# A graph network's first layer: the last source-tile groups split as 3, 2, 2, 2 instead of 3, 2, 4

**Trace summary.** How to read it: one execution, slowest core, us unless ns; L and a number is a source line. 1 busy time by engine, 2 the same in 40 slices (tenths; PEclk the granted TensorE clock), 3 DMA queues, 4 the chain that set the end, 5 groups by cost and what they waited for, 6 DMA issues and landing times. The chain is left out here.

```text
span 5449.0 us, 61236 instructions
## 1 busy us (share of the span) xinstructions
PE 3962.5 (73%) x17200; PEld 2924.0 (54%) x17200; DVE 2214.4 (41%) x5193; ACT 2484.5 (46%) x5161; POOL 1639.3 (30%) x1722
## 2 busy tenths in 40 slices
PE   0118877788799995999997999677777555555552
PEld 0106655566588884777765888444444343433332
DVE  8840111111333333333444111366666544444446
ACT  0025544456566664555555666355555322222221
POOL 1077777773000000000000000100000277777773
PEclk9998888899899998999998999788899777787776
DMA  9522332333645457899985454379999733333333
GB/s 394 243 77 84 113 92 77 95 96 101 186 146 151 150 147 190 218 229 224 223 203 151 143 145 144 94 275 345 347 346 346 264 103 103 102 103 102 101 104 97
DMA packets 849911, 933.69 MB, mean 171 GB/s; under 512 B 395129, under 2 KB 788513, under 8 KB 817906
## 3 DMA queue, kind: packets, MB, share of 16 engines
q1 hardware_dynamic: 691100, 708.67, 42.7%
q0 software_dynamic: 68640, 118.18, 7.8%
q10 hardware_dynamic: 89907, 103.65, 6.1%
HBM read 404.56 MB, written 395.56 MB: 147 GB/s over the span
## 5 line engine op out<-in xcount | busy, mean ns | idle before, releaser
L1858 POOL DMA_INDIRECT work<-rel_table,idx_rel x832 | 810.8, 975 | 1030.9 <-PEq L1864 777.8
L1872 PE MATMUL psum<-work,onehot 128*128 128x256 f32 x1664 | 602.1, 525 | 475.1 <-DMA work<-rel_table,idx_rel 336.6
L190 POOL DMA_INDIRECT count_t<-count_col,at_t x783 | 763.8, 975 | 247.5 <-issue 247.5
L1872 PEld LDWEIGHTS psum<-work,onehot 128*128 128x128 f32 x1664 | 414.5, 261 | 662.7 <-DVE work L1897 538.6
L1199 PE MATMUL psum<-hl_gcn,values_gcn 128*128 128x512 f32 x2450 | 645.3, 412 | 76.5 <-ACT values_gcn L1113 62.7
L787 PE MATMUL psum<-hl_first,values_first 128*128 128x512 f32 x2450 | 685.6, 402 | 0.0
L1848 ACT ACTIVATE onehot<-onehot,weight 128x128 f32<-128x128 f32 x832 | 265.5, 390 | 801.3 <-DVE onehot L1885 801.3
L1199 PE MATMUL psum<-hl_sage,values_sage 128*128 128x512 f32 x2450 | 588.7, 398 | 36.5 <-ACT values_sage L1113 25.4
L1897 DVE TENSOR_TENSOR work<-work,psum 128x256 f32 x832 | 350.7, 421 | 568.6 <-PE psum L1872 471.2
L1199 PE MATMUL psum<-hl_mean,values_mean 128*128 128x512 f32 x2450 | 560.2, 390 | 24.6 <-ACT values_mean L1113 23.1
L1199 PEld LDWEIGHTS psum<-hl_gcn,values_gcn 128*128 128x128 f32 x2450 | 456.4, 192 | 219.4 <-ACT values_gcn L1113 77.0
(11 more groups left out here) (296 smaller groups left out, 4684.1 us busy)
## 6 DMA issues: line engine op xcount, KB each, us to landing
rel_table<-bases_raw SPq DMA_DIRECT2D x131, 1024.0 KB
count_t<-state SPq DMA_DIRECT2D x50, 1568.0 KB, 28.6
chunk_sage<-count_t SPq DMA_DIRECT2D x225, 320.0 KB, 3.2
count_c<-chunk_gcn ACTq DMA_DIRECT2D x225, 320.0 KB
chunk_mean<-count_c SPq DMA_DIRECT2D x225, 320.0 KB, 3.1
state<-count_t SPq DMA_DIRECT2D x275, 256.0 KB, 3.0
rel_table<-stage SPq DMA_DIRECT2D x65, 1024.0 KB
rows<-by_base SPq DMA_DIRECT2D x392, 128.0 KB
```

The source lines that it names most:

```text
L190: pool.indirect_dma_start(count_t_flat, bass.IndirectOffsetOnAxis(at_t[:, col:col + 1], 0), count_col[:, col:col + 1], None).then_inc(scat ...
L1858: pool.indirect_dma_start(gathered[:, q % RING * GROUP + k, :], None, rows_dram, bass.IndirectOffsetOnAxis(idx_rel[:, pair:pair + 1], 0))\
L1872: ins = nc.tensor.matmul(products[:, slot, :], onehot[:, slot, :], gathered[:, g * GROUP + k, :], start=True, stop=True)
```

**Timings so far.**

| | us |
|---|---|
| median of 3 runs | 5442.9 |
| profiled execution | 5450.82 |
| its span | 5449.0 |
| GpSimd, scatter of the counts (L190, 783 issues) | 763.8 busy |
| TensorE, aggregation of the first layer (L787, 2450 matmuls) | 685.6 busy |
| ScalarE, conversion of the counts (L737, 650) | 390.2 busy |

**Task.**

```python
def _gnn_layer(x, row, col, W, b, g, beta):
    neigh = x[col]
    agg = segment_sum(neigh, row, n)              # row = src, col = dst
    deg = maximum(segment_sum(ones, row, n), 1)
    h = (x + agg / deg) @ W.T + b
    hn = layernorm(h) * g + beta
    return silu(hn)
```

**Modification.** The last group of four tiles becomes two groups of two, so that the first layer has 14 groups in place of 13. The last group is no longer as wide as the widest, and the assertion that asked for it goes.

```diff
-TILES0 = [4] * 10 + [3, 2, 4]
+TILES0 = [4] * 10 + [3, 2, 2, 2]
...
-            assert first_tile[NG0] == TILES and tiles[-1] == GT0
+            assert first_tile[NG0] == TILES
```

**Effect.** Run time stayed within half a per cent, down by 0.35%.

The changed kernel took 5423.45 us (median of 8 runs, 5417.88 to 5433.94) and the kernel before 5444.53 us beside it (8 runs). The ratio is 0.9965, with a 95% interval of 0.9954 to 0.9976, so 21 us less by the medians and 13 to 25 us by the interval. The profiled execution took 5423.4 us, its span is 5421.7 us.

What follows compares the result with a forecast made beforehand. The scatter of the counts was taken to set the pace until it ends, then the last tiles' work. A last group ending 4.5 us later and a lone end 10 us shorter gave 5.5 us faster: 5437.5 us, between 5427 and 5447.

Steps and rivals of the forecast that it cites:

- the forecast sum: End of the first layer: last group ends 4.5 us later, its end running alone is 10 us shorter, together 5.5 us faster.
- That the wait was there and that the split removes it: Last group of the first layer: some 10 us with nothing to multiply; after the split, loads can begin near 1298.
- the price of the added pass: Second pass over the 50 destination tiles: two groups at 39 us each, 78 us, against 73.5 us for the four-tile group.
- 1.8 had been allowed: Added two-tile groups: 39 us each instead of the traced 40.8 us, as two tiles end lighter than three.
- The lone end: End of the first layer's last group, running alone for 29.5 us: 3.5 us plus an estimated 6.5 us saved with two tiles.
- The time of the 48th count: Scatter of the counts: 48th batch counted at GpSimd's last issue, about 10 us before the last landing, allowing loads near 1298.
- The rival named: 48th batch counted only with the 49th: first two-tile group starts at 1308.53, 10 us over the sum, about 5447 us; no separate chance.

**Why the prediction was wrong.**

The changed kernel was forecast at 5437.5 us, between 5427 and 5447, and took 5423.45 us. The direction of the forecast sum (5.5 us faster) was right; its size was not.

**The main cause of the gain** is the wait of the last groups on the scatter of the counts. Before, the last group of four tiles could load nothing until all 49 batches had landed: its loads began at 1308.53 us, 9.8 us after the group ahead had ended, and its first conversion came 14.1 us after that end. Now the first two-tile group asks only for the batches of its own edges (48 by their share), its loads begin at 1292.29, 8.9 us before the group ahead ends, and its first conversion comes 3.1 us after that end. With the changed groups and the all-batches wait put back, the kernel took 5440.12 us, the time of the kernel before (ratio 0.9997). With the groups as before and the last batch of the scatter left out, so that the wait is gone, the stretch from the end of the two-tile group to the second layer's first loads took 90.9 us. That is as short as in the changed kernel (92.7 and 91.1 us), against 102.8 to 107.6 us in three traces with the old last groups and the wait.

**Point by point:**

- That the wait was there and that the split removes it: right. It was taken for some 10 us. Without it the group of four took 61.2 us in place of 73.5, 12.3 us less, of which 11.0 us are the earlier first conversion.
- **The step that failed is the price of the added pass, taken as 39 us for each of the two groups, 78 us in all.** The groups took 36.8 and 35.2 us, 72.1 us in all, and 35.2 and 35.2 us in a second trace of the same kernel. The forecast had the last group end 4.5 us later, although some 10 us of wait were gone, so its added pass cost over 14 us. Counted from the end of the group ahead, the last group ended 1.4 us earlier than before. The pass itself costs about 10 us: with the wait put back, the two groups need 1383.74 - 1314.03 = 69.7 us from the first conversion to the last end, where the one group of four needs 1372.29 - 1312.90 = 59.4 us.
- The 39 us came from a two-tile group of 40.8 us, and that length held two things that the added groups don't have. One is the end of three tiles ahead of it: at the full clock a two-tile group took 38.4 us behind three tiles and 35.2 us behind two, 3.2 us where 1.8 had been allowed. The other is a lower granted clock. The group behind three tiles took 40.8 or 40.9 us in the four traces in which its clock was 0.92, 39.9 us at 0.96 and 38.4 us in the three at 1.00, so the clock was worth 2.4 us in the trace used. The scatter beside it is not the reason: with the last batch left out, GpSimd was busy for 15 to 16 us of that group in place of 29 to 30, and the same 38.4 and 40.9 us stand. That the end of the third tile makes the 3.2 us is read from the rows (2 us more of TensorE's work); no run tested it alone.
- The lone end, forecast 10 us shorter, is 8.8 us shorter (20.6 us), and 9.8 us (19.7 us) with the wait put back: right. So the added pass and the shorter lone end nearly cancel, and what remains of the gain is the wait.
- The time of the 48th count was forecast near 1298 us, when GpSimd has made its last issue: wrong by 12.5 to 16.6 us, without harm. It was counted at 1281.4 us in the kernel before and at 1285.5 us in the changed one, 27 to 28 us ahead of the 49th. SyncE's queue came to this wait only behind the loads of the group ahead: it read the number to wait for at 1291.7 us, 6 us after the count. The rival named, that the 48th batch is counted only with the 49th, didn't occur.

**The sum as measured.** In the first pair of traces the last stretch of the first layer, from the end of the three-tile group to the second layer's first loads, fell by 11.2 us (143.8 to 132.6), of which 0.9 us lie in the group ahead, 1.4 in the last groups and 8.8 in the lone end. In all traces with the full computation it was 143.8, 146.0 and (with two extra groups at the front) 143.7 us with the groups as before, and 132.6 and 129.5 us with the changed ones: 13.4 us between the means.

**What is not explained.** With the failed step put right, the forecast would have been 11 to 13 us under the 5442.9 us it started from, 5430 to 5432 us and inside the stated range. What carried the measured time below 5427 us is the rest, and its cause stays open. The first comparison has 21 us (interval 13 to 25), a second one of the same two kernels 12 us (5441.04 to 5429.31, interval 9 to 19), and both intervals hold 13.4 us. The first pair of traces had a further 19 us in the later layers, which the change doesn't touch, most of it (10 us) in the third layer. From the second layer's first loads to the end, two executions of the kernel before took 4047.2 and 4031.5 us, two of the changed one 4027.8 and 4044.9 us. An extra group elsewhere in the first layer didn't bring a gain (ratio 0.9993). So it is taken as the spread of single executions; why the first comparison, by medians of 8 runs each, lies at the high side was not settled. The range, made for a sum of 5.5 us, left no room for it.

**What to carry to other kernels.**

Where a producer runs beside its consumers, cut the last pieces so that only the smallest one waits for the producer's end. Before pricing a smaller piece by a like one in the trace, look at what shares its time: here a group's length held the end of the group before it and the granted clock of that stretch, and both were different for the new pieces. An added pass can be paid for by a shorter lone end; then the wait removed is all that is gained. And look at what a wait consists of: here the last scatter landed 12.8 us after its issue, where 2.9 us was measured with the last batch left out, so the late landing itself may be worth a look before the consumers are cut smaller.

**What the runs showed of the hardware.**

GpSimd's queue ran ahead of GpSimd itself. The event that counts the 48th batch stands behind the last of the 783 scatter issues in program order, but the trace has it while 12 of them are still to start. The two events of that line in the kernel before, the 48th count and the 49th:

```profile
L196 POOLq EVENT_SEMAPHORE  x2: 17/17/17, 1281.4 to 1308.5; - x2
```

The first issue after it, and the last, on GpSimd:

```profile
1281.66 0.97 POOL L190 DMA_INDIRECT count_t<-count_col,at_t  x1 [0.30 <-issue]
...
1295.66 0.97 POOL L190 DMA_INDIRECT count_t<-count_col,at_t  x1 [0.30 <-issue]
```

From the first of these rows to the last there are 12 issues, one every 1.27 us, so 12 were queued when the queue went past the last, some 14 us before it started. The changed kernel shows 12 as well (event at 1285.5, issues from 1285.83 to 1300.12). The Trainium skill, page "Advanced Engine Details and Errata", section "Engine Queue Depths", gives GpSimd a depth of 8; the 12 counted here don't agree with it, if the profile's starts on GpSimd can be trusted to within a few issues. The landing 2.9 us after the last start, seen with the last batch left out, speaks for them. Work that waits on a count behind the last issue in program order was thus released earlier here than the rows of the engine suggest.

The clock fell in the gap. The first matmuls after it in the kernel before:

```profile
1313.68 0.58 PE L794 MATMUL psum<-values_first,ones_r 128*1 128x512 f32 x1 [13.01 <-ACT values_first L737]
1314.06 1.91 PE L787 MATMUL psum<-hl_first,values_first 128*128 128x512 f32 x4
...
1316.19 1.28 PE L787 MATMUL psum<-hl_first,values_first 128*128 128x512 f32 x4
...
1317.55 1.08 PE L787 MATMUL psum<-hl_first,values_first 128*128 128x512 f32 x4
```

TensorE had been idle for 13.0 us. The granted clock was 1.00 (the 2.4 GHz level) from 1298 to 1301 us and 0.50 (the 1.2 GHz level) from 1305 to 1316 us. At that lower level the first four matmuls took 1.91 us; those of the third step, as the clock came back to 1.00, took 1.08 us. This part of the wait's cost is small: from its first conversion to its end the last group of four took 59.4 us here and 58.1 us with the last batch left out, where there was no gap. A lower clock also came without this wait: 0.92 in the two-tile group ahead of it, and 0.95 in the first added group of the changed kernel's first trace.
